# A four-layer graph network stack on 8 cores: softplus as one activation, row sums on TensorE, the weight scale found from the loaded weights, and a subtraction moved to POOL

## What was changed

Five parts. `softplus` is one activation (`Softplus`, in place in PSUM) where `Abs`, `Exp` and `Ln` stood, with one addition on VectorE in place of two. Row sums of `adj` are products of `adjT` with a column of ones (`add_rows`). The scale of the weights comes from a bound, 128 x max|ihT| x max|msgT|, and max|hhT|, all taken from what was loaded; the folded products stay in PSUM and are split from there, with no copy in SBUF (`copy_fold` and `wide` go), and the packs are loaded right behind the first part of `x`. `node_low` runs on POOL. `hide0` and `hide1` are a product for each graph. The order of the calls on every engine and the bank of each use are new, and so is the number of filler products (348 before, 251 after).

```diff
+            def node_low(g):                                    # POOL, was VectorE
+                pool.wait_ge(node_hi_done, g + 1)
+                nc.gpsimd.tensor_tensor(node_lo[g][:], across(rows, GROUPS[g]), node_hi[g][:], ALU.subtract).then_inc(node_ready, 1)
             def sum_rows(g):
-                dve.wait_ge(adj_loaded[g], 16)
-                nc.vector.tensor_reduce(at(sums, GROUPS[g]), graphs(across(adj, GROUPS[g])), AX, ALU.add).then_inc(row_summed, 1)
-                here = at(row_inv, GROUPS[g])
-                dve.wait_ge(row_summed, g + 1)
-                nc.vector.tensor_scalar(here, at(sums, GROUPS[g]), ROW_EPS, None, ALU.add).then_inc(row_safe, 1)
+                here, ps = at(row_inv, GROUPS[g]), bank_of["add_rows"][g]
+                dve.wait_ge(rows_added, g + 1)
+                nc.vector.tensor_scalar(here, ps[:, 0:GB], ROW_EPS, None, ALU.add).then_inc(row_safe, 1)
+                nc.vector.tensor_copy(at(sums, GROUPS[g]), ps[:, 0:GB]).then_inc(row_summed, 1)
-            def extreme_of_fold(l):
-                dve.wait_ge(copied, l + 1)
-                nc.vector.tensor_reduce(ext[:, l:l + 1], wide[:, l, :], AX, ALU.max, apply_absolute_value=True)
-            def extreme_of_all():
-                nc.vector.tensor_reduce(ext[:, LAYERS + 1:LAYERS + 2], ext[:, 0:LAYERS + 1], AX, ALU.max)
+            def extreme_of_fold():
+                dve.wait_ge(fold_loaded, 16)
+                nc.vector.tensor_reduce(ext[:, 0:1], ihT, AX, ALU.max, apply_absolute_value=True)
+                nc.vector.tensor_reduce(ext[:, 1:2], fold_pack[:, GATES * P:], AX, ALU.max, apply_absolute_value=True)
             def peak_of_row():
-                nc.vector.tensor_reduce(peak[:], ps_row, AX, ALU.max).then_inc(peak_made, 1)
+                nc.vector.tensor_reduce(peak[:], ps_row.rearrange("o (t p) -> o t p", p=P), AX, ALU.max).then_inc(row_peaks, 1)
+                nc.vector.scalar_tensor_tensor(bound[:], peak[:, 0:1], float(P), peak[:, 1:2], ALU.mult, ALU.mult)
+                nc.vector.tensor_tensor(bound[:], bound[:], peak[:, 2:3], ALU.max).then_inc(peak_made, 1)
-            def add_relu(p):
-                nc.vector.scalar_tensor_tensor(across(x, part), seats(bank_of["l2_sum"][p], part), 0.0, across(x, part), ALU.max, ALU.add)
             def close2(p):
-                nc.vector.tensor_tensor(across(x, part), across(x, part), across(soft, part), ALU.add).then_inc(x3_done, 1)
+                dve.wait_ge(soft_done, p + 1)
+                nc.vector.tensor_tensor(across(x, part), seats(bank_of["l2_sum"][p], part), across(x, part), ALU.add)
-            def copy_fold(l):
-                nc.scalar.activation(wide[:, l, :], fold_bank[l][:, 0:GATES * P], ACT.Copy).then_inc(copied, 1)
-            def logarithm(p):
-                nc.scalar.activation(across(soft, part), seats(bank_of["l2_sum"][p], part), ACT.Abs).then_inc(abs_done, 1)
-                functions(LOG_TABLE)
-                nc.scalar.activation(across(soft, part), across(soft, part), ACT.Exp, scale=-1.0).then_inc(exp_done, 1)
-                nc.scalar.activation(across(soft, part), across(soft, part), ACT.Ln, bias=1.0).then_inc(log_done, 1)
+            def softplus(p):
+                functions(SOFT_TABLE)
+                nc.scalar.activation(here, here, ACT.Softplus).then_inc(soft_done, 1)
+            def add_rows(g):                                    # TensorE
+                for n, b in enumerate(GROUPS[g]):
+                    last = nc.tensor.matmul(ps[:, n:n + 1], of(adjT, b), ones[:], start=True, stop=True)
-                nc.tensor.matmul(seats(ps, part), w1[:, 0, :], across(rowsT, part), start=True, stop=True)
+                per_feature(ps, w1[:, 0, :], rowsT, PIECES[p]).then_inc(hid0_made, 1)
...
-            load_x(0) load_adjT(0) l0_pack load_adj(0) fold_pack load_x(1) hhT column_pack load_adjT(1) ...
+            load_x(0); load_fold(); load_hh(); load_columns(); load_l0(); load_adjT(0); load_x(1); load_adj(0); ...
-            warm("T", 148); l0_turn(0); warm("Q", 12); l0_products(0); fold(0); fold(1); l0_owns(0); l0_sum(0)
-            ... fold(2); fold(3); fold(4); ... transposes(0); ... row_of_extremes()
-            aggregate(0); l0_sum(2); spread_peak(); ... state_z(0); state_r(0); message_r(0)
+            warm("T", 136); l0_turn(0); row_of_extremes(); warm("Q", 17); spread_peak(); add_rows(0); l0_products(0)
+            l0_owns(0); fold(0); warm("Z", 7); l0_sum(0); ... fold(1); add_rows(3); transposes(0)
+            ... aggregate(0); l0_sum(2); l0_owns(3); state_h(0); state_r(0); transposes(1)
```

More of the change, by code:

```diff
@@ L36 @@
 FIRST_OF_LAYER = [STEP_LAYER.index(layer) for layer in range(LAYERS)]
-GATE_TABLE, LOG_TABLE = "sigmoid_and_others", "natural_log_exp_and_others"
+GATE_TABLE, SOFT_TABLE = "sigmoid_and_others", "softplus"
 GROUPS = [range(g * GB, (g + 1) * GB) for g in range(NG)]
@@ L44 @@
 LAST_PIECE = [max(p for p, group in enumerate(PIECE_GROUP) if group == g) for g in range(NG)]
[L47 to L60, removed]
+BANK_OF = dict(l0_turn="T J T Z".split(),
+               l0_products="T Z T X".split(),
+               l0_owns="X J H Z".split(),
+               l0_sum="H X T T".split(),
+               message_n="I I T I X I X J T X J I T J X X J X X J".split(),
+               out_turn="T T J I".split(),
+               lap_turn="T T T X".split(),
+               l2_turn="T R Z H J".split(),
+               l2_products="R Z T Z T".split(),
+               l2_sum="J T R Z T".split(),
+               mix="Z X J Z Z".split(),
+               hide0="R I T R I".split(),
+               hide1="H R I J J".split(),
+               project="J R H X I".split(),
+               fold="I J X J T".split(),
+               add_rows="H R R H".split())
 FOLD_PACK = dict(ihT=GATES * P, msgT=LAYERS * P)
@@ L148, in gnn_stack_kernel, with weights @@
         psT, psQ, psR, psZ, psH = (bank[n] for n in "T Q R Z H".split())
-        fold_bank = [psT, psQ, psR, psZ, psT]
-        ps_row, ps_peak = psR[0:1, 0:P], psR[:, P:P + 1]
+        ps_row, ps_peak = psR[0:1, 0:3 * P], psR[:, 3 * P:3 * P + 1]
         bank_of = {use: [bank[n] for n in names] for use, names in BANK_OF.items()}
+        def weights(n):
+            return hhT[:] if n == 0 else bank_of["fold"][n - 1][:, 0:GATES * P]
         class Norm:
@@ L213, in load_adj, with load_fold, load_hh, load_columns @@
                 sp.dma_start(across(adj, GROUPS[g]), c["adj_in"][:, bass.ts(g, W)]).then_inc(adj_loaded[g], 16)
+            def load_fold():
+                sp.dma_start(fold_pack[:], c["fold_in"]).then_inc(fold_loaded, 16)
+            def load_hh():
+                sp.dma_start(hhT[:], c["hhT_in"]).then_inc(hh_loaded, 16)
+            def load_columns():
+                sp.dma_start(column_pack[:], c["columns_in"]).then_inc(columns_loaded, 16)
+            def load_l0():
+                sp.dma_start(l0_pack[:], c["l0_in"]).then_inc(l0_loaded, 16)
+            def load_late():
+                sp.dma_start(late_pack[:], c["late_in"]).then_inc(late_loaded, 16)
             def turn_high(k):
@@ new lines, in _ @@
+            identity(); root0(0); root0(1); add_bias(0); root0(2); root0(3); add_bias(1); root1(0); add_bias(2); node_low(0)
+            root1(1); state_low(0); node_low(1); state_low(1); root1(2); keep(0); add_bias(3); state_low(2); keep(1)
+            node_low(2); state_low(3); root1(3); state_low(4); keep(2); state_low(5); keep(3); root_of_sums(0); state_low(6)
+            node_low(3); state_low(7); keep(4); root_of_sums(1); state_low(8); keep(5); root_of_sums(2); keep(6)
+            state_low(9); keep(7); state_low(10); root_of_sums(3); keep(8); state_low(11); keep(9); state_low(12)
@@ new lines, in _ @@
+            add_loops(0); keep(10); state_low(13); scale_adj(0); state_low(14); keep(11); keep(12); add_loops(1)
+            state_low(15); add_loops(2); scale_adj(1); state_low(16); keep(13); keep(14); state_low(17); keep(15); root2(0)
+            state_low(18); keep(16); keep(17); scale_adj(2); scale_adj(3); state_low(19); root2(1); keep(18); add_loops(3)
+            add_b2(0); root3(0); keep(19); root2(2); add_b2(1); root3(1); root2(3); root2(4); root3(2); add_b2(2); root3(3)
+            root3(4); add_b2(3); add_b2(4)
@@ L438, in split_low @@
                 dve.wait_ge(w_hi_done, n + 1)
[L439 to L444, removed]
+                nc.vector.scalar_tensor_tensor(w_lo[:, l, :], weights(n), wscale[:], w_hi[:, l, :], ALU.mult, ALU.subtract)\
+                  .then_inc(w_lo_done, 1)
             def aggregate_low(k):
@@ new lines, in _ @@
+            sum_rows(2); column_sums(2); sum_rows(3); gather(2); close0(2); aggregate_low(0); statistics1(2); nonzero(2)
+            split_low(2); reset(0); candidate(0); aggregate_low(1); take_new(0); update(0); scale_mask(); gather(3)
+            close0(3); statistics1(3); reset(1); candidate(1); aggregate_low(2); take_new(1); update(1); nonzero(3)
```

(82 more changed lines are left out.)

195 lines of the change are left out of this document (57 added, 138 removed).

## What the kernel has to compute

```python
h = relu(layernorm(x)); x = x + L0(h)   # each graph: 128 nodes x 128 features, float32
h = relu(layernorm(x)); x = x + L1(h)
h = relu(layernorm(x)); x = x + L2(h)
h = relu(layernorm(x)); x = x + L3(h)

L0: relu(concat([h, (adj / (adj.sum(-1) + 1e-8)) @ h]) @ weight + bias)
L1: five times, A = (adj != 0):
    agg = A^T @ (h @ weight[l])
    r = sigmoid(agg @ ih_r + h @ hh_r + b); z = sigmoid(agg @ ih_z + h @ hh_z + b)
    n = tanh(agg @ ih_n + b + r * (h @ hh_n + b)); h = (1 - z) * n + z * h
L2: xn = layernorm(h) * gamma + beta
    Lap = I - rsqrt(adj.sum(1)) * adj * rsqrt(adj.sum(2))
    softplus(xn @ W_self + (Lap @ xn) @ W_neigh)
L3: relu(((1 + eps) * h + adj @ h) @ W1 + b1) @ W2 + b2
```

## Baseline

| | before |
|---|---|
| time, median of 3 (lowest to highest) | 181.06 us (180.99 to 182.35) |
| profiled execution: its own time / span of the slowest core | 181.19 / 179.4 us |
| PE busy | 168.2 us (94%) x1269 |
| DVE busy | 147.8 us (82%) x434 |
| ACT busy | 129.8 us (72%) x234 |
| POOL busy | 96.7 us (54%) x103 |
| the chain that ended last, by engine | PE 59%, DVE 27%, issue 6%, ACT 3%, POOL 3% |
| granted TensorE clock, mean of the core | 0.99; 0.83 from 50 to 60 us, 1.00 in the other stretches |

### Profiler output for the unedited kernel

One profiled execution on the slowest core, in us unless ns is written; L12 is line 12 of the kernel. 1 busy time (PEld: TensorE's weight loads), 2 busy tenths in 40 slices (PEclk: granted clock), 3 DMA queues, 4 the chain that ended last, 5 costly groups with the idle time before them and its releaser, 6 DMA issues.

```text
span 179.4 us, 3667 instructions; the slowest of 8 cores (176.4 to 179.4 us)
## 1 busy us (share of the span) xinstructions
PE 168.2 (94%) x1269; PEld 113.7 (63%) x1269; DVE 147.8 (82%) x434; ACT 129.8 (72%) x234; POOL 96.7 (54%) x103
## 2 busy tenths in 40 slices
PE   7999998999879999999999999898997999999993
PEld 7998897855434555445455545554575697697793
DVE  1255999989948799989977799989999999988642
ACT  2315897999445999967785867664869889999740
POOL 1204664555526609779699887384672252725540
PEclk9999999999969999999999999999999999999999
DMA  5899300000302111522154124212020000001013
GB/s 127 163 248 338 145 0 0 5 0 0 62 0 59 29 31 29 92 59 59 34 87 87 30 59 60 38 37 46 0 62 2 0 5 0 0 0 62 7 51 117
DMA packets 20593, 10.01 MB, mean 56 GB/s; under 512 B 17888, under 2 KB 18400, under 8 KB 20576
## 3 DMA queue, kind: packets, MB, share of 16 engines
q1 hardware_dynamic: 20576, 9.78, 23.1%
HBM read 4.54 MB, written 1.05 MB: 31 GB/s over the span
## 4 chain that ended last, share of the span: by engine, by line
PE 59%; DVE 27%; issue 6%; ACT 3%; POOL 3%; DVEq 0%; POOLq 0%
PE ps_T L781 6%; PE ps_R L829 4%; PE ps_R L830 3%; PE ps_R L831 3%; PE ps_Z L829 3%; PE ps_Z L831 3%; PE ps_Z L830 3%; DVE norm_stats L336 3%; DVE rows L529 2%; DVE x L482 2%; PE ps_Q L849 2%; DVE state L474 2%; PE ps_H L829 2%; PE ps_Q L850 2%; PE ps_H L830 2%
## 5 line engine op out<-in xcount | busy, mean ns | idle before, releaser
L265 POOL TENSOR_TENSOR norm_rstd<-norm_var,minus_half 128x4 f32<-128x4 f32 (+1 forms) x18 | 17.7, 985 | 36.4 <-DVE norm_var L348 25.3
L291 POOL TENSOR_TENSOR state_lo<-state,state_hi 128x512 f16<-128x512 f32 x20 | 23.4, 1174 | 22.0 <-ACT state_hi L669 11.7
L296 POOL TENSOR_TENSOR kept<-zgate,state 128x512 f32<-128x512 f32 x20 | 25.5, 1273 | 5.5 <-ACT zgate L684 5.2
L620 ACT ACTIVATE rows<-x,norm_shift,norm_rstd 128x128 f32<-128x128 f32 x48 | 19.9, 485 | 5.6 <-POOL norm_shift L268 5.5
L678 ACT ACTIVATE rgate<-ps_R,brz,gscale 128x512 f32<-128x512 f32 x20 | 15.5, 775 | 6.2 <-PE ps_R L831 5.9
L336 DVE BATCH_NORM_STATS2 norm_stats<-x 128x6 f32<-128x128 f32 x64 | 14.1, 280 | 4.2 <-DMA x<-x_in 4.0
L449 DVE TENSOR_TENSOR agg_lo<-ps_Q,agg_hi 128x512 f16<-128x512 f32 x20 | 13.7, 686 | 4.2 <-ACT agg_hi L673 4.1
L684 ACT ACTIVATE zgate<-ps_Z,brz,gscale 128x512 f32<-128x512 f32 x20 | 15.6, 779 | 2.0 <-PE ps_Z L831 1.7
L673 ACT ACTIVATE agg_hi<-ps_Q 128x512 f16<-128x512 f32 x20 | 11.8, 592 | 5.4 <-PE ps_Q L850 5.4
L455 DVE SCALAR_TENSOR_TENSOR rgate<-ps_H,bhn,rgate 128x512 f32<-128x512 f32 x20 | 14.9, 746 | 0.9 <-ACT rgate L678 0.8
L849 PE MATMUL ps_Q<-pattern,node_hi 128*128 128x128 f16 x80 | 11.1, 219 | 2.8 <-issue 2.8
(11 more groups left out here) (304 smaller groups left out, 503.8 us busy)
## 6 DMA issues: line engine op xcount, KB each, us to landing
x<-x_in SPq DMA_DIRECT2D x4, 256.0 KB, 7.4
adjT<-adjT_in SPq DMA_DIRECT2D x4, 256.0 KB, 7.6
adj<-adj_in SPq DMA_DIRECT2D x4, 256.0 KB, 7.6
out<-hid SPq DMA_DIRECT2D x3, 256.0 KB, 2.5
fold_pack<-fold_in SPq DMA_DIRECT2D x1, 512.0 KB, 8.5
late_pack<-late_in SPq DMA_DIRECT2D x1, 448.0 KB, 8.4
node_hi<-state_hi SPq DMA_TRANSPOSE x16, 2.4
node_lo<-state_lo SPq DMA_TRANSPOSE x16, 2.5
```

The source lines that it names most:

```text
L265: nc.gpsimd.tensor_tensor(at(n.rstd, part), at(n.var, part), at(minus_half, part), ALU.pow)\
L291: nc.gpsimd.tensor_tensor(state_lo[g][:], state[g][:], state_hi[g][:], ALU.subtract).then_inc(state_ready, 1)
L296: nc.gpsimd.tensor_tensor(kept[g][:], zgate[g][:], state[g][:], ALU.mult).then_inc(kept_done, 1)
L620: last = nc.scalar.activation(of(rows, b), of(x, b), ACT.Relu, bias=n.shift[:, b:b + 1], scale=n.rstd[:, b:b + 1])
```

## Forecast, written ahead of the run

TensorE was taken to bound the middle, VectorE the stretches ahead and behind: 181.1 - 3 (start) - 0.5 (late additions) - 2 (softplus, end) + 1 (POOL) = 176.6 us, range 172.8 to 180.4.

## Measured

The edit saved 3.4% of the run time.

| | before | after |
|---|---|---|
| time, median (lowest to highest) | 181.38 us (180.99 to 182.35, 4 runs) | 175.66 us (174.60 to 177.95, 4 runs) |
| ratio to before, 95% interval | | 0.9657 [0.9586, 0.9729] |
| profiled execution: its own time / span of the slowest core | 181.19 / 179.4 us | 177.95 / 176.2 us |
| DVE busy | 147.8 us | 139.4 us |
| ACT busy | 129.8 us | 122.1 us |

A ratio leaves out the executions in which one die ran slower than the rest, while the times stand over all of them, so that a ratio can differ from the quotient of two times.

The account below looks back on a forecast made before the run.

Parts of the forecast that it names:

- the 9 us less that was forecast: Whole kernel, VectorE: low halves 2.7 us, row sums 2.0, fold maxima about 1.5 net, softplus additions 2.8 fall away.
- Middle, TensorE-bound, no gain: From 80 to 100 us TensorE is busy for all of 20.00 us and its gate products stay, so no gain.
- Start, 3 us earlier: Ahead of the first gate step: the first gate product can come some 3 us earlier, taken as 3 us off the kernel.
- the weight scale known before the folded products: Start: the row of maxima, released only at 29.97 us, can come before the first layer's sums; first gate product some 3 us earlier.
- a row sum at its reduction of 0.68 us: VectorE sheds four row sums of 0.68 us, less four small copies of about 0.2 us: 2.0 us.
- the one-column products are paid for by fewer filler products: On TensorE, the sixteen new one-column products are about paid for by fewer filler products.
- POOL takes 1.17 us where VectorE took 0.69 for a low half of the nodes, 1 us back: POOL's longer operation stands twice or so on the path, so 1 us of the gain is lost.
- End, softplus 2 us and late additions 0.5 us: Softplus and its shorter chain at the end save 2 us; late additions save 0.5 us beyond what TensorE absorbs.
- VectorE's two additions there (1.4 us): In VectorE's full stretch near 120 to 150 us, two softplus additions go, 1.4 us.
- The slower end that the prediction warned of: Around 50 to 60 us TensorE waits for low halves behind POOL work, clock halves, kernel takes 184 us; any slower result 0.11.

## Afterwards

### Why the prediction was right in its time and wrong in its parts

Forecast were 176.6 us and a start 3 us earlier, a middle without gain, about 2.5 us at the end and 1 us lost to POOL. Measured were 175.66 us against 181.38, ratio 0.9657 [0.9586, 0.9729]; differences in the kernel's time below are worked out from such ratios, and the median core is the middle one in span over all cores of the executions compared.

**The main cause.** VectorE and ScalarE have less to do (VectorE was busy for 138.4 and not 147.8 us, about the 9 us less that was forecast; ScalarE for 122.0 and not 129.8), and an order of calls made for the lighter engines uses it at the start and at the end: about 2.4 us were won ahead of the first state update and 3.7 us behind the last. Put back one at a time in the changed kernel, the three-activation softplus costs 6.7 us, the row sums on VectorE 2.6 us, the low halves on VectorE 2.0 us; all three together cost 12.4 us and leave a kernel 3.4% slower than the one before. The part and the order go together: the single softplus alone in the old order gave 0.9974 [0.9924, 1.0025], 0.9 us on the median core. These prices hold for the places at which the calls were put back, and for what a wait did to the clock: with the additions of the softplus at other places it cost 4 to 5 us more, and with the row sums on VectorE TensorE's granted clock was 0.50 from 40 to 42 us on one core, behind a wait.

**Middle, TensorE-bound, no gain: right.** From the first to the last state update it is 102 us before and after, and TensorE is busy for 20.00 of 20 us from 80 to 100 us in both (core 7).

**Start, 3 us earlier: right in size, wrong in its reason.** The first gate product came at 33.5 and not 36.1 us, the first state update at 40.8 and not 43.15. The prediction put this down to the weight scale known before the folded products. With the scale found late again the first gate product came 1.35 us later and the median core took 1.25 us more, less than half of what was forecast. The row sums weighed more: back on VectorE they left the first gate product at 33.8 us but moved the first update by 4.35 us (3.7 us on the cores that kept their clock), because a step of layer 0 on VectorE started at 36.56 and not 32.72 us on one core and TensorE waited 2.4 us for the PSUM bank that it empties. The first gate product was the wrong instant to watch; the first state update is the one that holds. The prediction also sized a row sum at its reduction of 0.68 us. On that core four VectorE instructions then ran beside POOL and took 2.7 us longer in sum; one is the small addition behind the reduction, 1.06 us from SBUF and 0.15 us from PSUM. That the one-column products are paid for by fewer filler products held: they took 3.35 us (core 7), and the fillers of the first 30 us fell from 16.31 to 13.00 us (core 6).

**POOL takes 1.17 us where VectorE took 0.69 for a low half of the nodes, 1 us back: wrong in sign.** This step failed. POOL's 1.16 us are as forecast, but the price was taken as a latency on the path, while the slots that VectorE got back are worth more. With the low halves on VectorE again the kernel took 177.90 us, 2.0 us more by the ratio and 3.0 us more on the median core. VectorE's own price was mistaken too: beside a busy POOL two of its low halves took 1.64 and 1.75 us and not 0.69.

**End, softplus 2 us and late additions 0.5 us: mis-sized.** The stretch behind the last update fell by 3.7 us. Of that, 2.25 us come back with the softplus put back in the new order; about 1.5 us are left for the order. TensorE has 25.89 and not 28.71 us of work behind that update, 0.7 us of the difference being fewer filler products and 0.3 us the last layer's products of one graph each. Ahead of it the softplus is worth more in the new order than the prediction allowed. The new order has its first two pieces ahead of the last update, where the old one had only the first. There one activation of 0.58 us in place of 0.60, 0.63 and 0.63 us, and one addition in place of two, save 3.8 us on one core. Against the kernel before this is no gain of those steps, which took 102 us in both; it is what lets layers 2 and 3 come forward at no cost. The prediction counted VectorE's two additions there (1.4 us) and left ScalarE out. The Trainium skill (ScalarE: Activation LUTs, section What ACT_TABLE_LOAD costs) has about 1283 ns for a table load and about 1380 ns of drain with it; the trace agrees on the load, 1.28 us, but shows no such drain (an activation starts 0.01 us behind a load's end, a load 0.02 us behind an activation's). Both kernels have four loads, so that none of the gain comes from there.

**The sum.** The terms that were too small (end, softplus) and those of the wrong size or sign (POOL, scale) cancelled in part, so that a forecast gain of 4.5 us stands near the measured 6; this nearness is luck as far as the parts go. What hides behind the net 6 us is larger: 12.4 us hang on the three operations in the new order, of which 6.2 us are the amount by which that order, with the old operations at these places in it, is slower than the old kernel (ratio 1.034).

The slower end that the prediction warned of, low halves stuck behind other work of POOL and TensorE's clock at half, did not come: the granted clock was 1.00 from 50 to 60 us on all cores. TensorE stood for 0.18 us ahead of the aggregate beside which POOL made the third low half (core 7).

Not tried: other places for the calls put back, row sums or low halves moved alone in the old order, the copy-free split of the folded products by itself, the products of one graph each in the last layer, and the number of fillers. How much of the order's effect is the order and how much the early scale is therefore open beyond the numbers above.

### What to carry to other kernels

Where engines run fixed lists with in-order waits, price an operation by what stands behind it in its own list and by the buffer that it frees, not by its duration alone: four reductions of 0.68 us put back moved the first update by 4.35 us, with the instructions that POOL then lengthened and the clock that fell behind the wait. An operation removed and a list rearranged are one change; measured apart, the single softplus was worth about 1 us or less in the old order and 6.7 us in the new. And when a part is undone to weigh it, look in the trace first whether the place of the calls put back made a wait of its own, and whether the clock fell behind it. Both happened with the additions of the softplus at other places (187.05 and 187.26 us where 181.81 and 180.73 us were reached without that wait).

### What the hardware showed that was not expected

A short VectorE instruction with its inputs in SBUF can last as long as the POOL instruction beside it. In the kernel before, core 7, an addition on four elements for each partition, and POOL:

```profile
24.74 1.27 POOL L285 TENSOR_TENSOR own<-own,l_pack 128x512 f32<-128x512 f32 x1
...
24.97 1.07 DVE L372 TENSOR_SCALAR row_inv<-sums 128x4 f32<-128x4 f32 x1
```

It ends at 26.04 us, POOL at 26.01; the three others like it on this core take 0.17 us. The same addition with its input in PSUM took 0.15 us in all four cases of the kernel after (0.151 to 0.153 us on core 7); one of them, on core 1 at 30.24 us, ran while POOL ran from 29.49 to 30.65 us. An instruction with two inputs in SBUF on VectorE went from 0.69 to 1.64 and 1.75 us in the same way, each ending 0.54 us behind POOL's. With the row sums put back, the same showed on an instruction of one input (1.19 us, ending 0.02 us behind POOL's) and on one of two (1.16 us, 0.55 us behind). The Trainium skill (GPSIMD Engine Reference, section 1. Specifications) says that POOL's SBUF interfaces are shared with VectorE, with contention for VectorE instructions in a two-port mode or with two SBUF inputs; the rows with two SBUF inputs agree, and in all these rows the wait lasts to the end of POOL's instruction. That the additions with one input ran in a two-port mode no row shows.

A wait of TensorE was followed by a lower clock: with the row sums put back TensorE was busy for 0.17 of 2 us from 36 to 38 us on one core, and its granted clock was 0.73 from 38 to 40 and 0.50 from 40 to 42 us.

An activation `Softplus` on 128 x 512 in place in PSUM took 0.58 us, no more than a copy of that size (0.59 to 0.60 us).

The four one-column products of a group, with a single moving column each, took 0.79 us on TensorE, close to the 0.89 us of four products 128 columns wide. A group has eight weight loads of 0.19 us, which overlap; that they set the pace fits this but is not shown.
